# Splitting the first attention maxima on GpSimd, with one value product, two copies and one projection moved

## The chip, the cores and the metric

The kernel runs on eight cores of one Trainium2 chip. Each core takes half of the 512 positions of one of four sequences, and no core waits for another. The time is the device time of the slowest of the eight cores, in microseconds (us); lower is better. TensorE is written PE in the rows, VectorE DVE, ScalarE ACT, GpSimd POOL and SyncE SP; PEld is TensorE's loading of weights, and a name with a q behind it (SPq, ACTq) is that engine's own queue at work on issuing a transfer.

## The reference, cut to what matters

```
h = e[token ids]                                    # 4 x 512 x 256
x = layernorm(h)
q, k, v = x Wq', x Wk', x Wv'                       # 16 heads of 16
h = h + softmax(q k' / 16) v                        # attention, no mask
y = layernorm(h); y_prev = y one position earlier
r = sigmoid((mu_r y + (1 - mu_r) y_prev) Wr')
k = (mu_k y + (1 - mu_k) y_prev) Wk'
h = h + r * (relu(k)^2 Wv')
```

The weights Wq and Wk are scaled up, so the scores are large; the maximum of each row of scores has to be taken off before the exponential, and it has to be exact to more than bf16.

## The kernel before, in words

A core has 256 queries of its own (two tiles of 128), 512 keys (four tiles) and 16 heads. It gathers the rows of the table, normalises them, transposes them (`xnT`) and projects them. Queries and keys are cut into three bf16 parts (a first part on ScalarE, a second on VectorE, a third on GpSimd), and transfers put the parts into `q_stack` and `k_stack`, so that one bf16 product of a stack gives a score with the products of several parts added up.

The attention has two passes. In the first, `scores_for_max(n)` makes the scores of one head for 128 queries and `maximum(n)` reduces them on VectorE to a negative row maximum, for n from 0 to 31. Four heads make a group G (0 to 7). Each group's four maxima are then split in two bf16 halves (`m_part`: a cast, and a subtraction that gives the rest), transposed on TensorE (line 988), copied to `mT` on ScalarE (line 497) and sent by a transfer (`fill_maxima`, line 264) into two further rows of `q_stack`. In the second pass `scores_transposed(s, i)` (line 950) makes the scores with keys on the partitions and the maximum taken off by those two rows. Each step s does two heads, two steps a group; `exp` on ScalarE (line 577) and the weighted sums (line 970) follow. So step 0 needs the first group's transfer and step 2 the second group's.

Nothing plans the order. Each engine has its program written out by hand and runs it strictly in that order; semaphores tie the engines together. Eight maxima are taken ahead of step 0 (`AHEAD`). Between them stand a product for one row of the neighbouring half (`halo_s`), the transposition of group 0's maxima and the eight products of the values (`values`, line 890), by the table `VALUES_AFTER`. `SHARED` says where the transpositions stand; `AT_ONCE` lists those whose copy ScalarE makes ahead of the exponential of that step instead of behind it.

In the stretch that the change touches:

- VectorE splits the first group (`split_first`, lines 792 and 794) behind its maximum 3; GpSimd splits all other groups (`split_max`, lines 367 and 369), in a program that begins with the third parts of queries and keys (lines 342 to 385).
- SyncE issues, in this order: transfers of first and second parts, the wait for `mT` of group 0 and `fill_maxima(0)`, then eight transfers of parts into the two stacks (line 256), then the wait for `mT` of group 1 and `fill_maxima(1)`.
- ScalarE issues two of those transfers itself (lines 561 and 562) and then copies `mT` of group 0.
- At the front, TensorE transposes tile 3 of the normalised rows (line 871) and then projects tile 1 of the first keys (`project(K0A, 1)`, line 881), tiles 2 and 3 (`K0B`) and the rest.

Of the kernel before, what the change touches and what calls it, by code (L numbers as in the profile page):

```python
# [17 lines left out]
ALU = mybir.AluOpType  # L18
# [11 lines left out]
GH = 4  # L30
# [4 lines left out]
GROUPS = len(GROUP)  # L35
# [22 lines left out]

MASKED = 2
MASKED_TERMS = ((0, 0), (1, 0), (0, 1))  # L60
VALUES_AFTER = {(-1, 2): 3, (-1, 6): 3, (-1, 8): 2}
WQ, WK, WV, WR, WF, WO = range(6)
HALO = TQ
QUAD = 32
# [29 lines left out]
              ((2, MIDDLE), "halo_row", 0)]  # L94


AT_ONCE = [("mT", GROUPS - 2)]

SUMS_AT = ([range(0)] * 3 + [range(NT)] + [range(2 * (s % 2), 2 * (s % 2) + 2) for s in range(4, LEAD + 1)]
           + 2 * [range(NT), range(0)])  # L100
# [5 lines left out]
def build(nc, ids, e, w, mu, consts_in, out):  # L106
    ctx = ExitStack()
    with ctx:
# [143 lines left out]
        def fill(engine, c, is_k, part, slot, signal):  # L252

            stack, parts = (k_stack, k_part) if is_k else (q_stack, q_part)
            first = slot if slot < MAX_SLOTS else KM + slot - MAX_SLOTS
            engine.dma_start(stack[first:first + (D - 1) * MAX_SLOTS + 1:MAX_SLOTS, c * NH:(c + 1) * NH, :],  # L256
                             parts[:, c, part, :]
                             ).then_inc(signal, 16)
# [65 lines left out]
        def _(pool):  # L324
# [27 lines left out]
            def without_first_part(u, nth):  # L352
                whole, parts, rest = operands(u)
                pool.wait_ge(unit_out, u + 1)
                nc.gpsimd.tensor_tensor(rest, whole, parts[:, 0], ALU.subtract).then_inc(rest_ready, 1)

            def third_part(u, nth, signal):
                whole, parts, rest = operands(u)
                pool.wait_ge(rest_ready, nth)
                pool.wait_ge(part1_ready, u + 1)  # L360
                nc.gpsimd.tensor_tensor(parts[:, 2], rest, parts[:, 1], ALU.subtract).then_inc(signal, 1)
# [18 lines left out]
            fill(nc.gpsimd, 0, True, 2, 4, filled_pool)  # L380
            without_first_part(K1, 2)
            third_part(K1, 2, part2_late)
            without_first_part(Q1, 3)
            third_part(Q1, 3, part2_late)
            split_max(1)
# [67 lines left out]
        def _(act):  # L453
# [104 lines left out]
            for c in range(NC):  # L558
                nc.scalar.activation(halo_q_heads[:, c, :], consts[:, MASK0:MASK0 + QUAD], ACT.Copy,
                                     scale=halo_q[:, NC - 1 - c:NC - c]).then_inc(halo_heads_ready, 1)  # L560
            fill(nc.scalar, 1, False, 0, 1, filled_max_other[1])
            fill(nc.scalar, 1, True, 0, 2, filled_max_other[1])
            shared("mT", 0)
            shared("halo_s", 0)
            v_out(0)
            v_out(1)
# [45 lines left out]
        def _(dve):  # L612
# [173 lines left out]
                nc.vector.scalar_tensor_tensor(y[:, t, cols], gated[:, t, cols], 0.5, h2[:, t, cols],  # L786
                                               ALU.mult, ALU.add).then_inc(y_ready, 1)

            def split_first():
                nm = neg_max[:, 0:GH]  # L790
                dve.wait_ge(mx_reduced, GH)
                nc.vector.tensor_copy(m_part[:, 0, 0, :], nm).then_inc(m_first, 1)
                dve.wait_ge(m_first, 1)
                nc.vector.tensor_tensor(m_part[:, 0, 1, :], nm, m_part[:, 0, 0, :], ALU.subtract).then_inc(m_split, 1)

            for n in range(AHEAD):
                maximum(n)
                if n == 0:
                    dve.wait_ge(halo_q_ready, 1)
                    second_part(Q1)  # L800
                if n == GH - 1:
                    split_first()
                for kind, i in SHARED_AT[-1, n + 1]:
                    shared(kind, i)
            for s in range(STEPS):
# [44 lines left out]
        def _(pe):  # L850
# [215 lines left out]
            project(K0A, 0)  # L1066
            project(Q0, 1)
            transpose_norm(2)
            transpose_norm(3)
            project(K0A, 1)  # L1070
            project(K0B, 2)
            project(K0B, 3)
            halo_query(0)
# [9 lines left out]

            for n in range(AHEAD):
                scores_for_max(n)
                for kind, i in SHARED_AT[-1, n + 1]:
                    shared(kind, i)
                values_after((-1, n + 1))
# [108 lines left out]
```

## Time and profile before

| | us |
|---|---|
| median of 3 runs | 67.65 (67.61 to 68.33) |
| the profiled execution, its own time | 67.91 |
| its span, on the slowest core (1) | 66.1 |
| spans of cores 0 and 2 to 7 | 66.0, 65.4, 65.5, 65.6, 65.2, 65.6, 65.2 |
| busy on that core: TensorE, VectorE, ScalarE, GpSimd | 58.4, 45.3, 36.3, 30.0 |

The span goes from the first to the last instruction; the time is the device's and is 1.8 us longer. Busy TensorE is 88% of the span, yet no engine is busy all the time in every stretch, so what an edit is worth is read at its place: which wait ended last there.

### The profile page before, as it was taken

The page shows a single profiled execution, that of the slowest core. Times are in us where ns is not written, and L with a number is a line of the kernel's source. Part 1 is how long each engine was busy: PE and PEld are TensorE (multiplying, and loading weights), DVE is VectorE, ACT ScalarE, POOL GpSimd, SP SyncE. Part 2 cuts the span into 40 slices and gives each one's busy share as a digit, 9 for nine tenths or more (in the row PEclk, how much of TensorE's full clock was granted, in tenths as well). Part 3 has the DMA queues.
Part 4 walks back from the last instruction along what each step waited for, and adds up shares of the span by engine and source line. Part 5 has one row for each costly group of instructions (what it writes and reads, how often), then busy time and mean ns, then how long its engine had stood idle before and what let it go on. Part 6 is the DMA issues. An engine that isn't in the chain of part 4 may idle for free.

```text
span 66.1 us, 1791 instructions; the slowest of 8 cores (65.2 to 66.1 us)
## 1 busy us (share of the span) xinstructions
PE 58.4 (88%) x676; PEld 42.6 (64%) x676; DVE 45.3 (69%) x110; ACT 36.3 (55%) x80; POOL 30.0 (45%) x63
## 2 busy tenths in 40 slices
PE   0899988979999969989899999999989997998930
PEld 0899966779965155556457666666568964866820
DVE  3273791649996998598585777777866738937760
ACT  0070455486464035574486897975769768439400
POOL 5177882336988960202020184838688156030000
DMA  0485451145799993464050050400000000000022
GB/s 0 57 188 153 126 152 21 29 144 127 169 126 226 208 123 54 129 156 120 15 140 20 6 169 2 157 6 0 11 0 1 0 10 0 0 0 0 0 80 78
DMA packets 5194, 4.96 MB, mean 75 GB/s; under 512 B 978, under 2 KB 4210, under 8 KB 5186
## 3 DMA queue, kind: packets, MB, share of 16 engines
q1 hardware_dynamic: 4578, 3.81, 26.0%
q0 software_dynamic: 320, 0.85, 5.0%
q10 hardware_dynamic: 288, 0.20, 2.5%
q8 instruction: 5, 0.08, 0.6%
q14 instruction: 3, 0.02, 0.1%
HBM read 2.18 MB, written 0.26 MB: 37 GB/s over the span
## 4 chain that ended last, share of the span: by engine, by line
PE 53%; DMA 13%; DVE 9%; SPq 8%; POOL 6%; issue 5%; ACT 2%; DVEq 0%
PE ps_st L950 10%; PE ps_pv L970 8%; SPq L256 7%; DMA h_all<-e,id_c 6%; PE ps_mx L929 6%; POOL h_all L335 5%; DVE neg_max L664 4%; DMA id_i<-ids 3%; PE ps_bg L992 3%; PE ps_st L881 3%; DMA q_stack<-mT 3%; PE ps_mx L881 2%; PE ps_st L890 2%; PE ps_mx L917 2%; PE ps_st L1039 2%
## 5 line engine op out<-in xcount | busy, mean ns | idle before, releaser
L664 DVE TENSOR_REDUCE neg_max<-ps_mx 128x1 f32<-128x512 f32 x32 | 20.6, 685 | 5.7 <-PE ps_mx L929 5.6
L577 ACT ACTIVATE probs<-ps_st 128x1024 f32<-128x1024 f32 x16 | 16.2, 1022 | 3.2 <-PE ps_st L950 2.8
L856 PE MATMUL ps_mx<-ident_b 128*128 128x128 bf16 x94 | 8.4, 268 | 2.2 <-POOL ident_b L329 1.9
L950 PE MATMUL ps_st<-q_stack,k_stack 98*128 98x128 bf16 x128 | 9.6, 220 | 0.3 <-DMA q_stack<-mT 0.3
L929 PE MATMUL ps_mx<-k_stack,q_stack 96*128 96x512 bf16 (+1 forms) x30 | 9.4, 382 | 0.2
L856 PEld LDWEIGHTS ps_mx<-ident_b 128*128 128x128 bf16 x94 | 7.9, 126 | 2.5 <-POOL ident_b L329 1.9
L950 PEld LDWEIGHTS ps_st<-q_stack,k_stack 98*128 98x128 bf16 x128 | 8.0, 99 | 2.1 <-issue 1.3
L367 POOL CAST m_part<-neg_max 128x4 bf16<-128x4 f32 x7 | 1.3, 187 | 14.5 <-DVE neg_max L664 14.5
L970 PE MATMUL ps_pv<-probs,v_aug 128*32 128x128 f32 x192 | 7.5, 278 | 0.1
L970 PEld LDWEIGHTS ps_pv<-probs,v_aug 128*32 128x32 f32 x192 | 4.6, 109 | 2.6 <-issue 2.0
L335 POOL DMA_INDIRECT h_all<-e,id_c x4 | 4.1, 1023 | 2.4 <-DVE id_c L621 1.6
L929 PEld LDWEIGHTS ps_mx<-k_stack,q_stack 96*128 96x128 bf16 (+1 forms) x30 | 2.6, 96 | 3.2 <-DVE neg_max L664 2.4
L497 ACT COPY mT<-ps_bg 8x128 bf16<-8x128 bf16 x7 | 1.7, 250 | 5.0 <-PE ps_bg L988 5.0
L411 POOL TENSOR_TENSOR rden<-sums,minus_one 128x4 f32<-128x4 f32 x4 | 4.1, 1019 | 0.7 <-ACT sums L500 0.7
L890 PE MATMUL ps_st<-wT,xnT 128*128 128x256 f32 x16 | 4.2, 392 | 0.0
L629 DVE BATCH_NORM_STATS2 stats<-h_all 128x6 f32<-128x256 f32 x4 | 1.7, 426 | 3.0 <-DMA h_all<-e,id_c 3.0
L890 PEld LDWEIGHTS ps_st<-wT,xnT 128*128 128x128 f32 x16 | 2.9, 189 | 0.7 <-issue 0.2
L342 POOL TENSOR_TENSOR rstd<-mean_var,half 128x1 f32<-128x1 f32 x4 | 2.2, 595 | 2.4 <-DVE mean_var L634 2.4
L458 ACT ACT_TABLE_LOAD x1 | 1.3, 1283 | 3.5 <-DVE known L623 3.5
L650 DVE TENSOR_SCALAR q_masked<-q_part,consts 128x256 bf16<-128x256 bf16 x2 | 3.0, 1502 | 0.0
L992 PE MATMUL ps_bg<-ident,pvT 128*128 128x128 f32 x8 | 2.5, 318 | 0.5 <-ACT pvT L491 0.5
L423 POOL TENSOR_TENSOR rstd<-mean_var,half 128x1 f32<-128x1 f32 x2 | 1.1, 562 | 3.5 <-DVE mean_var L751 3.5
(153 smaller groups left out, 104.9 us busy)
## 6 DMA issues: line engine op xcount, KB each, us to landing
wT<-w SPq DMA_DIRECT2D x6, 256.0 KB, 2.7
k_stack<-k_part SPq DMA_DIRECT2D x9, 128.0 KB, 3.3
q_stack<-q_part SPq DMA_DIRECT2D x10, 64.0 KB, 2.3
k_stack<-k_part POOLq DMA_DIRECT2D x2, 128.0 KB, 3.6
k_stack<-k_part ACTq DMA_DIRECT2D x1, 128.0 KB, 5.4
q_stack<-mT SPq DMA_DIRECT2D x8, 2.0 KB
out<-y SPq DMA_DIRECT2D x1, 128.0 KB, 1.7
out<-y SPq DMA_DIRECT2D x2, 64.0 KB, 1.6
```

The lines of the kernel that those rows point to most:

```text
L256: engine.dma_start(stack[first:first + (D - 1) * MAX_SLOTS + 1:MAX_SLOTS, c * NH:(c + 1) * NH, :], parts[:, c, part, :]).then_inc(signal, 16)
L335: nc.gpsimd.indirect_dma_start(h_all[:, t, :], None, e, bass.IndirectOffsetOnAxis(ap=id_c[:, t:t + 1], axis=0)).then_inc(gathered[t], 16)
L411: nc.gpsimd.tensor_tensor(rden[:, G, :], heads[:, :, D], minus_one[:], ALU.pow).then_inc(rden_pool, 1)
L577: nc.scalar.activation(probs[:, first:first + PAIR].rearrange("p h t q -> p (h t q)"), ps_st[s % 2][:].rearrange("p h t q -> p (h t q)"), ...
L664: nc.vector.tensor_reduce(neg_max[:, n:n + 1], ps_mx[n % 2][:], AX.X, ALU.max, negate=True).then_inc(mx_reduced, 1)
L856: mm(bank[:, 0:P], ident_b[:], ident_b[:], start=True, stop=True)
L881: last = mm(unit_bank[u][:, tile * P - t0:(tile + 1) * P - t0 + extra], wT[:, m, k, c * P:(c + 1) * P], xnT[:, k, tile * P:(tile + 1) * P ...
L890: last = mm(v_bank[t // 2][:, (t % 2) * C:(t % 2 + 1) * C], xnT[:, c, own(t)], wT[:, WV, c, :], start=(c == 0), stop=(c == NC - 1))
L929: mm(ps_mx[n % 2][:], q_stack[0:rows, head, own(t)], k_stack[0:rows, head, :], start=True, stop=True).then_inc(mx_ready, 1)
L950: last = mm(ps_st[s % 2][:, i, kt, :], k_stack[0:KS + NM, g * GH + h, own(kt)], q_stack[0:KS + NM, g * GH + h, own(t)], start=True, stop=True)
L970: last = mm(pv_bank[G][h * VW:(h + 1) * VW, :], v_aug[:, kt, g * GH + h, :], probs[:, (G % 2) * GH + h, kt, :], start=(kt == 0), stop=(kt ...
L992: last = nc.tensor.transpose(ps_bg[:, 0:P], pvT[:, i % 2, :], ident[:])
```

## The change

It changes five things.

1. VectorE's `split_first` is gone. GpSimd runs `split_max(0)` in its place, between the third part of the second keys (K1) and the rest of the second queries (Q1).
2. On TensorE one of the eight value products moves from behind the transposition of group 0's maxima to ahead of it (`VALUES_AHEAD`, behind the scores of head 5).
3. ScalarE copies `mT` of group 0 ahead of its two transfers instead of behind them.
4. ScalarE copies `mT` of group 1 ahead of the exponential of step 0 instead of behind it (`AT_ONCE`).
5. On TensorE `project(K0A, 1)` stands ahead of `transpose_norm(3)` instead of behind it.

```diff
-VALUES_AFTER = {(-1, 2): 3, (-1, 6): 3, (-1, 8): 2}
+VALUES_AHEAD = {GH + 1: 1}
+VALUES_AFTER = {(-1, 2): 3, (-1, 6): 2, (-1, 8): 2}
...
-AT_ONCE = [("mT", GROUPS - 2)]
+AT_ONCE = [("mT", 1), ("mT", GROUPS - 2)]
...
             without_first_part(K1, 2)
             third_part(K1, 2, part2_late)
+            split_max(0)
             without_first_part(Q1, 3)
             third_part(Q1, 3, part2_late)
             split_max(1)
...
+            shared("mT", 0)
             fill(nc.scalar, 1, False, 0, 1, filled_max_other[1])
             fill(nc.scalar, 1, True, 0, 2, filled_max_other[1])
-            shared("mT", 0)
             shared("halo_s", 0)
...
-            def split_first():
-                nm = neg_max[:, 0:GH]
-                dve.wait_ge(mx_reduced, GH)
-                nc.vector.tensor_copy(m_part[:, 0, 0, :], nm).then_inc(m_first, 1)
-                dve.wait_ge(m_first, 1)
-                nc.vector.tensor_tensor(m_part[:, 0, 1, :], nm, m_part[:, 0, 0, :], ALU.subtract).then_inc(m_split, 1)
...
-                if n == GH - 1:
-                    split_first()
...
             transpose_norm(2)
+            project(K0A, 1)
             transpose_norm(3)
-            project(K0A, 1)
             project(K0B, 2)
...
             for n in range(AHEAD):
                 scores_for_max(n)
+                for _ in range(VALUES_AHEAD.get(n, 0)):
+                    values(*next(of_values))
                 for kind, i in SHARED_AT[-1, n + 1]:
                     shared(kind, i)
                 values_after((-1, n + 1))
```

How the order on two engines stands before and after follows. The line numbers of the changed kernel are a few lower on TensorE and one higher on GpSimd. First GpSimd, from the first keys' third part to the split of the second group (`k_rest` and `q_rest` are what the first part leaves); before:

```order
L350 TENSOR_TENSOR k_part<-k_rest,k_part 128x512
L256 DMA k_stack<-k_part 16x8x512
L355 TENSOR_TENSOR k_rest<-k_full,k_part 128x512
L361 TENSOR_TENSOR k_part<-k_rest,k_part 128x512
L355 TENSOR_TENSOR q_rest<-q_full,q_part 128x256
L361 TENSOR_TENSOR q_part<-q_rest,q_part 128x256
L367 CAST m_part<-neg_max 128x4
L369 TENSOR_TENSOR m_part<-neg_max,m_part 128x4
```

and now:

```order
L351 TENSOR_TENSOR k_part<-k_rest,k_part 128x512
L257 DMA k_stack<-k_part 16x8x512
L356 TENSOR_TENSOR k_rest<-k_full,k_part 128x512
L362 TENSOR_TENSOR k_part<-k_rest,k_part 128x512
L368 CAST m_part<-neg_max 128x4
L370 TENSOR_TENSOR m_part<-neg_max,m_part 128x4
L356 TENSOR_TENSOR q_rest<-q_full,q_part 128x256
L362 TENSOR_TENSOR q_part<-q_rest,q_part 128x256
L368 CAST m_part<-neg_max 128x4
L370 TENSOR_TENSOR m_part<-neg_max,m_part 128x4
```

A cast and a subtraction of the first group have come in ahead of the two instructions on the second queries. Next TensorE from the masked scores of heads 0 and 1 to the step's last value products (L929 or L922 are scores for maxima, L988 or L981 the transposition of the split maxima, L890 or L883 values); before:

```order
L917 MATMUL ps_mx<-k_part,q_masked 128x512 x6
L890 MATMUL ps_st<-wT,xnT 128x256 x3
L929 MATMUL ps_mx<-k_stack,q_stack 128x512 x2
L998 MATMUL ps_pv<-k_full,halo_q_heads 32x512 x2
L929 MATMUL ps_mx<-k_stack,q_stack 128x512 x2
L988 MATMUL ps_bg<-ident_b,m_part 8x128
L890 MATMUL ps_st<-wT,xnT 128x256 x3
L929 MATMUL ps_mx<-k_stack,q_stack 128x512 x2
L890 MATMUL ps_st<-wT,xnT 128x256 x2
```

and now:

```order
L910 MATMUL ps_mx<-k_part,q_masked 128x512 x6
L883 MATMUL ps_st<-wT,xnT 128x256 x3
L922 MATMUL ps_mx<-k_stack,q_stack 128x512 x2
L991 MATMUL ps_pv<-k_full,halo_q_heads 32x512 x2
L922 MATMUL ps_mx<-k_stack,q_stack 128x512 x2
L883 MATMUL ps_st<-wT,xnT 128x256
L981 MATMUL ps_bg<-ident_b,m_part 8x128
L883 MATMUL ps_st<-wT,xnT 128x256 x2
L922 MATMUL ps_mx<-k_stack,q_stack 128x512 x2
L883 MATMUL ps_st<-wT,xnT 128x256 x2
```

One of the three value products behind the transposition stands ahead of it. Last, TensorE at the front (L871 or L864 transpose the normalised rows, two instructions a tile; L881 or L874 project, two instructions a tile; `ps_bg` takes the first queries, `ps_mx` the first keys); before:

```order
L881 MATMUL ps_mx<-xnT,wT 128x128 x2
L881 MATMUL ps_bg<-xnT,wT 128x128 x2
L871 MATMUL ps_st<-ident,xn 128x128 x4
L881 MATMUL ps_mx<-xnT,wT 128x128 x6
L898 MATMUL ps_pv<-xnT,wT 128x1 x2
```

and now:

```order
L874 MATMUL ps_mx<-xnT,wT 128x128 x2
L874 MATMUL ps_bg<-xnT,wT 128x128 x2
L864 MATMUL ps_st<-ident,xn 128x128 x2
L874 MATMUL ps_mx<-xnT,wT 128x128 x2
L864 MATMUL ps_st<-ident,xn 128x128 x2
L874 MATMUL ps_mx<-xnT,wT 128x128 x4
L891 MATMUL ps_pv<-xnT,wT 128x1 x2
```

Two of the six products of the first keys have come in between the transpositions of tiles 2 and 3.

## Rows read from the trace of the kernel before

**Rows 1.** The page: its first line, and the chain that ended last, by engine.

```profile
span 66.1 us, 1791 instructions; the slowest of 8 cores (65.2 to 66.1 us)
...
PE 53%; DMA 13%; DVE 9%; SPq 8%; POOL 6%; issue 5%; ACT 2%; DVEq 0%
```

**Rows 2.** The chain of waits in order of time: start us, us, engine, tile, line.

```profile
19.84 1.29 PE ps_st L890 x6
...
21.49 1.30 DVE neg_max L664 x2
...
22.82 0.18 DVE m_part L792
...
23.02 0.58 DVE m_part L794
...
23.73 0.23 PE ps_bg L988
...
23.99 0.26 ACT mT L497
...
24.27 0.67 SPq L264
...
24.98 0.55 SPq L256
...
29.34 0.58 SPq L256
...
29.97 1.87 DMA q_stack<-mT
...
31.89 0.62 PE ps_st L950 x8
```

**Rows 3.** Timeline of PE at step 2: start, us, operation, [idle before it, releaser].

```profile
31.89 0.62 PE L950 MATMUL ps_st<-q_stack,k_stack 98*128 98x128 bf16 x8 [0.33 <-DMA q_stack<-mT]
```

**Rows 4.** Timeline of POOL, 22.9 to 27.7 us.

```profile
22.91 0.67 POOL L355 TENSOR_TENSOR q_rest<-q_full,q_part 128x256 f32<-128x256 f32 x1
...
27.16 0.18 POOL L367 CAST m_part<-neg_max 128x4 bf16<-128x4 f32 x1 [2.84 <-DVE neg_max L664]
27.42 0.20 POOL L369 TENSOR_TENSOR m_part<-neg_max,m_part 128x4 bf16<-128x4 f32 x1
```

**Rows 5.** Timeline of PE, ACT and POOL at the front, 13.6 to 16.7 us.

```profile
13.64 0.44 PE L871 MATMUL ps_st<-ident,xn 128*128 128x128 f32 x2 [0.34 <-DVE xn L640]
...
13.92 1.50 PE L881 MATMUL ps_mx<-xnT,wT 128*128 128x128 f32 x12
...
14.12 0.37 ACT L469 COPY xnT<-ps_st 128x256 f32<-128x256 f32 x1
...
14.56 0.37 ACT L474 CAST k_part<-ps_mx 128x256 bf16<-128x256 f32 x1
...
15.30 0.66 POOL L355 TENSOR_TENSOR q_rest<-q_full,q_part 128x256 f32<-128x256 f32 x1 [0.39 <-ACT q_full L479]
...
15.46 0.37 ACT L474 CAST k_part<-ps_mx 128x256 bf16<-128x256 f32 x1 [0.25 <-PE ps_mx L881]
...
16.12 0.55 POOL L256 DMA_DIRECT2D k_stack<-k_part  x1 [0.16 <-issue]
```

**Rows 6.** Core 2, timeline of PE at the same place of the program.

```profile
12.50 0.60 PE L871 MATMUL ps_st<-ident,xn 128*128 128x128 f32 x4
```

**Rows 7.** Timeline of ACT, 21 to 33.6 us.

```profile
21.05 0.61 ACTq L256 DMA_DIRECT2D k_stack<-k_part  x1
...
27.10 0.58 ACT L484 COPY v_aug<-ps_st 128x512 f32<-128x512 f32 x1 [1.46 <-PE ps_st L890]
...
32.55 1.02 ACT L577 ACTIVATE probs<-ps_st 128x1024 f32<-128x1024 f32 x1 [0.69 <-PE ps_st L950]
```

**Rows 8.** The page's DMA issues: tile, queue, count, KB each, us to landing.

```profile
k_stack<-k_part ACTq DMA_DIRECT2D x1, 128.0 KB, 5.4
```

**Rows 9.** Timeline of PEld: the weight load of head 12's scores.

```profile
29.71 0.09 PEld L929 LDWEIGHTS ps_mx<-k_stack,q_stack 48*128 48x128 bf16 x1 [0.47 <-DVE neg_max L664]
```

## The prediction

> **What bounds the kernel now.** I read the page's first line and its chain by engine, then the chain of waits in order of time, then the timelines of the engines that the chain passes, then the other cores. Of the 66.1 us span 53% of the chain is TensorE and 8% is SyncE issuing transfers [rows 1]. The chain of waits shows where SyncE comes in, and the reader is to see one unbroken run there [rows 2]: VectorE's maxima of heads 2 and 3 end at 22.79; its split of the first group follows, cast at 22.82 and subtraction at 23.02, and ends at 23.60; TensorE transposes at 23.73; ScalarE copies at 23.99, done at 24.25; SyncE issues the first maxima at 24.27, then eight transfers of parts, the first at 24.98 and the last from 29.34, and the second maxima at 29.97; these land, and step 2's scores start at 31.89. From 24.25 to 31.89 are 7.64 us in which SyncE only goes through its list. TensorE had stood idle for 0.33 us by then [rows 3], so the rest of the program (head scores, transposition and step 0 and 1) was ready for step 2 at 31.56.
>
> So step 2 starts at the later of two times: the first copy of maxima plus 7.64 (Sync's list), and TensorE's own readiness. Most of TensorE's 53% of the chain lies behind 31.89, so a shift of step 2 goes to the end unless a later wait takes it back.
>
> **The change, part by part.** The sum is made against the profiled execution, 67.91 us with a span of 66.1; the median of the three runs is 0.26 lower, 67.65.
>
> *The split on GpSimd.* It takes the place that the second queries' rest has now, 22.91 [rows 4]. By then the four maxima are there (22.79). A split on GpSimd takes 0.46 from the start of its cast to the end of its subtraction, 27.16 to 27.62 [rows 4]. It ends at 22.91 + 0.46 = 23.37, against 23.60: 0.23 sooner. What is pushed back by 0.46 on GpSimd are the two third-part instructions of the second queries and the split of the second group, which waited 2.84 us for its maxima [rows 4]: covered; without that cover it would be 0.46 on the second copy, which Sync does not ask for before 29.97.
>
> Here a rule and the row part. The row gives a subtraction on GpSimd 0.20 us and the one on VectorE 0.58, which ended with GpSimd's instruction from 22.91 to 23.58 [rows 2, 4]. The Trainium skill, page GPSIMD Engine Reference, section Engine selection, says the contrary of what is done here: elementwise work with two inputs belongs on VectorE, and GpSimd is about twice as slow at it. By that rule the split would lose and not win; what that gives is a rival below. I take the row.
>
> *VectorE without the split.* It is free 0.78 us sooner (22.82 to 23.60). That moves its maxima 4 to 7, not Sync's list. It counts towards TensorE's readiness.
>
> *The value product ahead.* Three value products take 1.29 us, so one takes 0.43 [rows 2]. It fills part of the time in which TensorE waits for the split; head 5's scores start when maximum 3 is there, 22.79, and I estimate them at half a value product, 0.22. 22.79 + 0.22 + 0.43 = 23.44, about when the split reaches TensorE (23.37 plus the 0.13 from 23.60 to 23.73, 23.50). Cost: nothing to 0.1. It leaves 0.43 less behind the transposition, again for readiness.
>
> *The projection ahead of the last transposition.* TensorE waits 0.34 us for tile 3's rows [rows 5]. Twelve records of projections take 1.50, so the four of this one take 0.5; they start when the transposition of tile 2 is through and end about when tile 3 comes. I expect the transposition of tile 3 to slip by 0 to 0.1. Behind it ScalarE copies at 14.12 to 14.49 and could then cast the first keys at once; it began at 14.56, since the projection stood behind the transposition. The next key block ended 0.25 us later than ScalarE wanted it [rows 5], and GpSimd, whose first long instruction began at 15.30 behind ScalarE's work, then waited 0.16 for that block's first part [rows 5]. The gain for GpSimd's whole row, down to its third part of K1 and so to the split, lies between 0 (tile 3 slips, the waits move elsewhere) and 0.26 (0.10 + 0.16). I take 0.15, the middle leaning up, since no idle time stands ahead of the instruction at 22.91 [rows 4]. The maxima have to be 0.15 sooner too; TensorE reaches heads 2 and 3 sooner by up to 0.2, unless the stacks' transfers land later than that.
>
> This part helps only cores whose last gathered rows came late, as on the slowest one. Core 2 transposes both tiles in one go, without a pause [rows 6]; there the projection pushes tile 3 back by up to 0.4 and the copies behind it by about 0.15. Its span is 65.4 against 66.1, and it wins the 0.23 as well, so such cores don't become the slowest.
>
> *ScalarE.* Its copy of the first maxima waits for TensorE before and after, so it follows the split. Its two issues of 0.61 each [rows 7] now come behind the copy, ahead of work that ends before a wait of 1.46 us for TensorE [rows 7]: 1.22 in 1.46, covered; without that cover the exponential of step 0 would be late. The copy of the second maxima comes ahead of that exponential and may hold it back by 0.8; the exponential of step 2 waits 0.69 us for its scores [rows 7], so 0.69 of that is covered, and the 0.1 left would fall on ScalarE behind step 2's scores, where the chain does not pass [rows 2]. It also brings nothing, since Sync is still at its list: 29.97 - 0.38 = 29.59, a good microsecond past that copy.
>
> *The sum.* Sync's list starts 0.23 + 0.15 = 0.38 sooner; readiness moves by 0.38 or more (0.38 for the transposition, up to 0.43 for the product) from 31.56. Step 2 at 31.89 - 0.38 = 31.51; execution 67.91 - 0.38 = 67.53, on the median 67.27. I forecast **67.3 us**. With the unknowns at their ends: 0.23 - 0.1 = 0.13 to 0.49 less, 67.16 to 67.52.
>
> **Rivals.**
>
> 1. *The front gives nothing*: the waits of 0.25 and 0.16 only move. Then 0.23 remains, 67.65 - 0.23 = 67.42. For it: ScalarE's order is untouched and tile 3's copy still stands ahead of the first keys' cast. Chance 0.20.
>
> 2. *ScalarE's transfers land late, and it gets slower.* They are what head 12 waits for. Now the larger lands 5.4 us after its issue [rows 8], at 21.05 + 5.4 = 26.45, well ahead of head 12 at 29.71 [rows 9]. Issued behind the copy it starts at about 23.87 + 0.02 + 0.61 = 24.5. Readiness is 31.56 - 29.71 = 1.85 behind head 12, so it decides from a landing time of 5.55 us on (24.5 + 5.55 + 1.85 = 31.9, where step 2 starts now). With 5.8, a little over the row, step 2 starts at 32.15, 0.26 later than now: 67.9. Against it: Sync's list has by then barely begun again, and with 5.4 it is still 0.14 sooner than now. The Trainium skill, DMA: Bandwidth & Descriptors, section Issuing engines are not separate DMA queues, has the transfers of all issuing engines interleave on the same 16 engines; by that a transfer from ScalarE would not queue up behind Sync's list, which lowers this chance, and it would get no engines of its own. Chance 0.10.
>
> 3. *GpSimd is slow at it*: a subtraction takes twice VectorE's 0.58, 1.16. The split ends at 22.91 + 0.26 + 1.16 = 24.33, 0.73 late, 68.4. Against it: 0.20 in the rows. Chance 0.03. This is what the rule of Engine selection in the Trainium skill (GPSIMD Engine Reference) would make of the edit.
>
> 4. *More than Sync's list is shortened.* Were the eight issues quicker, step 2 would be free down to readiness: 31.56 - 0.38 - 0.43 = 30.75, 1.14 sooner, 66.5; half of that 67.1. Against it: from the first to the last of the eight they come at one pace, (29.97 - 24.98) / 8 = 0.62. Chance 0.07.
>
> 5. *Nothing arrives*: step 2 moves and a later wait, at the maxima of the last heads, takes it back: 67.65. Against it: that wait hangs on scores behind step 2. Chance 0.08.
>
> The forecast keeps 0.52. A measurement of this kernel can tell about 1%, 0.68 us, from no change. The range from 66.95 to 67.85 holds the forecast, rivals 1 and 5, and half each of rivals 2 and 4: some 0.88 by the list, which leaves room for what the list misses. Faster by over 1%, below 66.97: 0.09 (most of rival 4 and a little of the forecast). Slower by over 1%, above 68.33: 0.05 (rival 3 and a little of rival 2). Within 1%: 0.86.
>
> **What the changed profile would show.** Right: the cast of the first maxima on GpSimd at 22.7 to 22.9 and its subtraction of 0.2; Sync's first maxima at 23.8 to 24.1, the second 5.7 later; step 2's scores still waiting for the transfer, now for 0.6 to 1 us, as TensorE is ready earlier still; no idle time ahead of tile 3's transposition on the slowest core. Wrong: head 12 waiting for ScalarE's transfer (rival 2); a long subtraction (rival 3); eight issues at another pace (rival 4); step 2 no longer waiting for the second maxima, which would mean that TensorE's readiness is late and the change has taken the wait over.

## The result and the profile after

| | before, same chip | changed |
|---|---|---|
| median, us (lowest to highest) | 67.97 (67.61 to 69.01), 5 executions | **69.67** (69.07 to 70.57), 5 executions |
| ratio changed / before | | **1.020**, 95% interval 1.014 to 1.026 |
| changed kernel again, in a later set | 68.31, 17 executions | 69.07, 8 executions; 1.014 (1.006 to 1.023) |

The forecast was 67.3, between 66.95 and 67.85. The kernel got slower by about 2%. The profiled execution took 69.07 with a span of 67.3. (The intervals leave out executions that the comparison takes for disturbed; the counts of cores further down take all executions, since this disturbance is what they count.)

The page of the changed kernel: its first line, its row of the granted TensorE clock in tenths by slices of the span, and its chain by engine.

```profile
span 67.3 us, 1791 instructions; the slowest of 8 cores (65.2 to 67.3 us)
...
PEclk9999999999999999999856999999999999999999
...
PE 62%; DMA 11%; SPq 8%; DVE 4%; ACT 4%; issue 4%; POOL 2%; DVEq 0%
```

TensorE's share of the chain rose from 53% [rows 1] to 62%, and there is a row that the page of before did not have: the granted clock fell for some slices. The chain of waits of this core (4), in the columns of [rows 2], shows where.

```profile
22.58 0.63 PE ps_st L883 x2
...
23.68 0.67 SPq L265
...
24.39 0.55 SPq L257
...
28.91 0.60 SPq L257
...
29.55 1.89 DMA q_stack<-mT
...
31.49 0.62 PE ps_st L943 x8
...
33.17 0.88 PE ps_st L943 x8
...
34.90 1.87 PE ps_pv L963 x32
...
36.81 0.55 PE ps_st L943 x8
```

Down to step 2 it is the same run as in [rows 2]: one transfer of maxima, eight of parts, the second maxima, step 2 at 31.49. Behind it eight products of scores take 0.88, and again 0.55 from 36.81 on; 32 of weighted sums take 1.87. The stretch between is at half speed. The windows of core 4 say the same (length, then busy time and count of PE, PEld, DVE, ACT and POOL, then the granted clock, the DMA share and GB/s); the last fence is core 0 at the same place of the program.

```profile
31.00:33.00 2.00, 1.51 (x14) 0.80 (x14) 0.67 (x2) 0.85 (x1) 0.00 (x0) 1.00 0.24 30
33.00:34.00 1.00, 1.00 (x11) 0.90 (x10) 0.75 (x2) 0.53 (x2) 0.18 (x1) 0.62 0.59 221
34.00:35.00 1.00, 1.00 (x7) 0.17 (x8) 0.49 (x1) 0.92 (x1) 0.21 (x2) 0.50 0.00 0
36.00:37.00 1.00, 1.00 (x22) 0.68 (x15) 0.00 (x0) 0.17 (x2) 0.00 (x0) 0.68 0.00 0
```

```profile
34.00:35.00 1.00, 1.00 (x34) 0.87 (x33) 1.00 (x2) 0.64 (x1) 0.15 (x1) 1.00 0.00 0
```

From 34 to 35 us core 4 did 7 matmuls at a granted clock of 0.50 (1.2 GHz), core 0 did 34 others at 1.00 (2.4 GHz). What stood ahead is the same on both: the longest pause that TensorE has in the program's middle, now 0.94 to 0.96 us where [rows 3] had 0.33. Core 4, then core 0, timeline of PE; then the span and mean granted clock of three cores:

```profile
31.49 0.62 PE L943 MATMUL ps_st<-q_stack,k_stack 98*128 98x128 bf16 x8 [0.96 <-DMA q_stack<-mT]
```

```profile
31.35 0.62 PE L943 MATMUL ps_st<-q_stack,k_stack 98*128 98x128 bf16 x8 [0.94 <-DMA q_stack<-mT]
```

```profile
core 0: 65.5 us, clock 0.999
...
core 2: 67.0 us, clock 0.975
...
core 4: 67.3 us, clock 0.975
```

Two of eight cores fell (2 and 4), both behind that pause, and both end 1.0 us or more behind every other core. The time is that of the slowest core, so one of eight is enough. I call a core *hit* when its mean clock over an execution is under 0.985; the others show 0.994 to 1. In the five executions of the changed kernel 12 of 40 cores were hit and none of the five was without one; hit cores have a median span of 67.3, the others 65.6: a fall costs 1.7 us here and 1.5 in the later set (67.2 against 65.7).

The second half of the result is that cores that are not hit gained nothing: 65.6 is what unhit cores of the kernel before have too (65.5). The table is worked out from the timelines of PE and SP of all eight cores, one profiled execution each: medians, in us from the start of the masked scores (L917, now L910), which takes a core's late gather out.

| us from the masked scores | before | changed |
|---|---|---|
| first maxima's transposition starts | 5.35 | 5.40 |
| SyncE issues the first maxima | 5.88 | 5.94 |
| SyncE issues the second maxima | 11.58 | 11.65 |
| TensorE ready for step 2 | 13.27 | 12.78 |
| step 2 starts | 13.47 | 13.51 |
| pause ahead of step 2 | 0.17 | 0.81 |

SyncE's list, which was to start 0.38 sooner, starts where it did. Only TensorE's readiness moved, by 0.49, and that became pause. In the kernel before, TensorE waits a second time, for the split ahead of the first transposition, by 0.50 to 0.52 on all eight cores; here on core 1:

```profile
23.73 0.22 PE L988 MATMUL ps_bg<-ident_b,m_part 128*8 128x128 bf16 x1 [0.51 <-DVE m_part L794]
```

In the changed kernel the value product fills that wait. So TensorE's two pauses of about 0.5 and 0.17 have become one of 0.81.

### The profile page after: what moved, and what is told of

It is laid out like the page before. It is cut to its first block, busy times and chain, and to the rows that moved or that the text cites. A ratio compares the mean times of both kernels' runs of the same rounds, so it can differ in the third digit from the quotient of the medians.

```text
span 67.3 us, 1791 instructions; the slowest of 8 cores (65.2 to 67.3 us)
## 1 busy us (share of the span) xinstructions
PE 59.5 (88%) x676; PEld 42.8 (64%) x676; DVE 44.6 (66%) x108; ACT 36.2 (54%) x80; POOL 30.4 (45%) x65
## 4 chain that ended last, share of the span: by engine, by line
PE 62%; DMA 11%; SPq 8%; DVE 4%; ACT 4%; issue 4%; POOL 2%; DVEq 0%
PE ps_st L943 10%; PE ps_pv L963 10%; PE ps_mx L922 8%; SPq L257 7%; DMA h_all<-e,id_c 5%; PE ps_mx L874 3%; PE ps_bg L985 3%; PE ps_st L883 3%; DMA q_stack<-mT 3%; PE ps_st L874 3%; DMA id_i<-ids 2%; PE ps_bg L874 2%; PE ps_st L864 2%; DVE neg_max L666 2%; PE ps_mx L910 2%
## 5 line engine op out<-in xcount | busy, mean ns | idle before, releaser
L922 PE MATMUL ps_mx<-k_stack,q_stack 96*128 96x512 bf16 (+1 forms) x30 | 9.8, 398 | 0.2
L849 PE MATMUL ps_mx<-ident_b 128*128 128x128 bf16 x94 | 7.6, 257 | 1.9 <-POOL ident_b L330 1.9
L849 PEld LDWEIGHTS ps_mx<-ident_b 128*128 128x128 bf16 x94 | 7.4, 119 | 2.1 <-POOL ident_b L330 1.9
L963 PE MATMUL ps_pv<-probs,v_aug 128*32 128x128 f32 x192 | 8.4, 302 | 0.1
L963 PEld LDWEIGHTS ps_pv<-probs,v_aug 128*32 128x32 f32 x192 | 5.2, 119 | 3.3 <-issue 2.6
L922 PEld LDWEIGHTS ps_mx<-k_stack,q_stack 96*128 96x128 bf16 (+1 forms) x30 | 2.6, 99 | 2.8 <-DVE neg_max L666 2.5
L883 PE MATMUL ps_st<-wT,xnT 128*128 128x256 f32 x16 | 4.4, 398 | 0.0
L883 PEld LDWEIGHTS ps_st<-wT,xnT 128*128 128x128 f32 x16 | 2.8, 189 | 1.1 <-issue 0.7
L343 POOL TENSOR_TENSOR rstd<-mean_var,half 128x1 f32<-128x1 f32 x4 | 2.3, 563 | 2.2 <-DVE mean_var L636 2.2
L460 ACT ACTIVATE h_known<-h_all,known 128x256 f32<-128x256 f32 x2 | 1.0, 508 | 3.5 <-DMA h_all<-e,id_c 3.5
```

Of the source, the lines that this page charges most:

```text
L849: mm(bank[:, 0:P], ident_b[:], ident_b[:], start=True, stop=True)
L883: last = mm(v_bank[t // 2][:, (t % 2) * C:(t % 2 + 1) * C], xnT[:, c, own(t)], wT[:, WV, c, :], start=(c == 0), stop=(c == NC - 1))
L922: mm(ps_mx[n % 2][:], q_stack[0:rows, head, own(t)], k_stack[0:rows, head, :], start=True, stop=True).then_inc(mx_ready, 1)
L963: last = mm(pv_bank[G][h * VW:(h + 1) * VW, :], v_aug[:, kt, g * GH + h, :], probs[:, (G % 2) * GH + h, kt, :], start=(kt == 0), stop=(kt ...
```

## The experiments

**The theory:** the edits make TensorE ready sooner and leave SyncE's list in place, so the pause ahead of step 2 grows; behind a longer pause the granted clock falls to half on some cores. **Rivals:** ScalarE's later transfers or its copy ahead of the exponential cost the time; or the clock falls by itself, whatever the pause. Twelve runs followed, in three sets of four, each set on one chip together with the kernel before. The clock's base rate is the kernel before: 34 of 600 cores hit in 75 executions (9 of 232, 16 of 232, 9 of 136 in the three sets).

### 1. Fill the pause

```diff
@@ after, scores_transposed
+                if s == 2 and i == 0:
+                    pe.wait_ge(exp_done, s - 1)
+                    keep_warm(12, st_bank[0])
```

> The changed kernel with twelve 128x128 matrix products of an identity, whose result nobody reads, in TensorE's pause ahead of step 2's scores (0.66 to 0.96 us on the eight cores of the changed kernel's profile); they wait for the exponential of step 0, long done, and so fill the pause without moving anything else. Theory (the longer pause, after which the granted clock fell to 0.5 for some 3.3 us on cores 2 and 4, cost those cores 1.6 us): no core's granted clock falls behind step 2, and the time goes from 69.7 to between 67.2 and 67.7 us. Rival 1 (ScalarE's later copies and fills, or the second maxima ahead of its exponential, cost the time): the time stays at 69 us or more, whatever the clock does. Rival 2 (the clock falls by itself, whatever the program does there): one or two cores of the profile are still at 0.975 or less.

Measured: ratio 1.002 (0.997 to 1.007), median 68.47 of 12; 5 of 96 cores hit, the base rate. On core 0 twelve products stand where the pause was and step 2 starts when it did (the changed kernel: 31.35):

```profile
30.35 0.84 PE L849 MATMUL ps_st<-ident_b 128*128 128x128 bf16 x12
31.36 0.62 PE L946 MATMUL ps_st<-q_stack,k_stack 98*128 98x128 bf16 x8 [0.17 <-DMA q_stack<-mT]
```

The profiled execution has one hit core (3), and not behind step 2: its clock is low from about 11.7 to 15.1 us, behind the pause of the front in which TensorE waits for gathered rows:

```profile
9.64 0.62 PE L864 MATMUL ps_st<-ident,xn 128*128 128x128 f32 x2 [1.36 <-ACT xn L466]
```

So the 2% go when the pause goes, with ScalarE's edits still in: the first rival falls as an explanation of the 2%. My 67.2 to 67.7 was missed: I had still counted on a gain elsewhere in the change, and there is none. One core at 0.975 is also what the second rival foretold, but its fall is at the front and the share is the base rate; falls at the front stay.

### 2. Lengthen the pause of the kernel before

```diff
@@ before, SyncE
+            nc.sync.dma_start(spare[...], q_part[:, 1, 1, :]).then_inc(spared, 16)
             sp.wait_ge(taken["mT"], 2)
             fill_maxima(nc.sync, 1)
```

> The kernel before with one more transfer of the size of a second maxima's fill, to a tile that nobody reads, on SyncE's list ahead of the transfer of the second maxima; all else stays. It makes that transfer, and so step 2, later by one issue (about 0.6 us by SyncE's own rows), and TensorE's pause ahead of step 2 longer by the same: 0.6 to 1.0 us in place of 0 to 0.4. Theory: on at least one core of the profile the granted clock falls behind step 2, and the time is 69.2 to 70.4 us (0.6 for the issue, 1.6 for the clock on the hit core). Rival 1 (the other edits cost the time): 0.6 us and no more, 68.0 to 68.5 us, no core below 0.98. Rival 2: the clock falls as seldom as in the kernel before.

Measured: 69.69, ratio 1.019 (1.013 to 1.026); median pause 0.74; 10 of 56 cores hit, in every one of 7 executions, as expected. The kernel before, with none of the edits, became as slow as the changed one by a longer pause; step 2 itself is 0.51 later (13.98), so the rest is the clock. Its profiled core 2 was hit twice, behind the pause of the front and behind that of step 2; timeline of PE, then windows:

```profile
9.74 0.62 PE L874 MATMUL ps_st<-ident,xn 128*128 128x128 f32 x2 [1.55 <-ACT xn L467]
...
33.45 0.62 PE L953 MATMUL ps_st<-q_stack,k_stack 98*128 98x128 bf16 x8 [0.96 <-DMA q_stack<-mT]
```

```profile
12.00:14.00 2.00, 2.00 (x11) 2.00 (x11) 0.85 (x3) 0.78 (x2) 0.55 (x1) 0.50 0.50 137
...
33.00:35.00 2.00, 1.55 (x14) 0.80 (x14) 0.67 (x2) 0.89 (x1) 0.00 (x0) 1.00 0.22 51
...
36.00:38.00 2.00, 2.00 (x30) 1.29 (x32) 1.29 (x2) 0.89 (x1) 0.20 (x1) 0.50 0.00 0
```

### 3. Lengthen the pause of the changed kernel

The same added transfer, in the changed kernel.

> The changed kernel with one more transfer to a tile that nobody reads on SyncE's list ahead of the second maxima's, which makes the pause ahead of step 2 some 0.6 us longer: 1.3 to 1.6 us. Theory: more cores are hit than in the changed kernel, 40 in a hundred or more, in every run; 70 to 71.5 us, of which 0.6 us are the issue itself. Rival (the falls do not hang on the pause): the share of hit cores stays as in the changed kernel, and only the 0.6 us are added.

Measured: 71.44, ratio 1.053 (1.041 to 1.064); median pause 1.36; 45 of 56 cores hit, seven of eight in the profiled execution. Core 0 stayed at 0.50 from 33 to almost 40 us (mean 0.951 over the execution); core 4 had as long a pause and was the one that did not fall. Timeline of PE on core 0, a window of it, and core 4:

```profile
32.13 0.62 PE L946 MATMUL ps_st<-q_stack,k_stack 98*128 98x128 bf16 x8 [1.44 <-DMA q_stack<-mT]
```

```profile
36.00:38.00 2.00, 2.00 (x34) 1.51 (x33) 1.10 (x2) 0.41 (x1) 0.00 (x0) 0.50 0.00 0
```

```profile
32.70 0.62 PE L946 MATMUL ps_st<-q_stack,k_stack 98*128 98x128 bf16 x8 [1.43 <-DMA q_stack<-mT]
```

### 4. The changed kernel again

> The changed kernel, as it is, beside the others of this set: what share of its cores is hit on the same chip as theirs and as the kernel before. Theory: every run or nearly every run has a hit core, 20 to 40 in a hundred cores against 4 to 7 in the kernel before; 69 to 70.5 us. Rival (the falls of the first look were the state of that chip at that time): 4 to 7 in a hundred, and 67.6 to 68.3 us.

Measured: 69.07, ratio 1.014 (1.006 to 1.023), 17 of 64 cores hit, every one of 8 executions; the kernel before beside it 9 of 136. The rival by which the falls belong to the chip is dead: beside each other on one chip the two kernels differ by a factor of four in hit cores. The profiled execution of this set has no fall behind step 2, though its pauses there are 0.72 to 0.91; its one hit core (7) fell at the front, from about 11.5 to 14.9 us.

### 5. No value product ahead

```diff
-VALUES_AHEAD = {GH + 1: 1}
-VALUES_AFTER = {(-1, 2): 3, (-1, 6): 2, (-1, 8): 2}
+VALUES_AHEAD = {}
+VALUES_AFTER = {(-1, 2): 3, (-1, 6): 3, (-1, 8): 2}
```

> The changed kernel with the value product back behind the transposition of the first maxima (none ahead, three again at the later place); the split stays on GpSimd. By the changed kernel's rows on core 1 the split ends at 23.21 us and the value product holds the transposition to 23.63. Theory: the transposition now starts 0.02 us behind the split's end, SyncE's list and step 2 start some 0.3 to 0.4 us earlier, and TensorE, which has the product still before it, is ready no earlier; the pause ahead of step 2 shrinks from 0.66 to 0.96 us to some 0.3 to 0.6 us. Unhit cores end 0.3 us earlier than the changed kernel's, and the clock falls on fewer cores (of the changed kernel's 40 core executions 12 were hit, of the kernel before 9 of 232): 67.3 to 68.3 us. Rival 1 (ScalarE's order or the exponential behind the second maxima costs the time): 69 us or more. If the value product cost nothing, as the prediction took it, then step 2 starts where the changed kernel's does.

Measured: 68.02, ratio 0.995 (0.989 to 1.000), 2 of 96 cores hit. From the masked scores: transposition at 5.12 (changed 5.40, before 5.35), second maxima 11.37, step 2 13.28, pause 0.41; unhit cores 65.4. In the changed kernel's core 1 the split is over at 23.21 and TensorE is still at the product until 23.63; POOL, then PE:

```profile
23.01 0.20 POOL L370 TENSOR_TENSOR m_part<-neg_max,m_part 128x4 bf16<-128x4 f32 x1
```

```profile
23.00 0.70 PE L883 MATMUL ps_st<-wT,xnT 128*128 128x256 f32 x2
23.63 0.22 PE L981 MATMUL ps_bg<-ident_b,m_part 128*8 128x128 bf16 x1
```

Without it TensorE waits for the split, as it should if the split is what counts; core 1 of this version:

```profile
22.65 0.22 PE L981 MATMUL ps_bg<-ident_b,m_part 128*8 128x128 bf16 x1 [0.27 <-POOL m_part L370]
...
30.82 0.62 PE L943 MATMUL ps_st<-q_stack,k_stack 98*128 98x128 bf16 x8 [0.36 <-DMA q_stack<-mT]
```

The product costs the list 0.28 us, a little more than the split on GpSimd gives (5.35 to 5.12, 0.23).

### 6. The split back on VectorE

`split_max(0)` is taken out of GpSimd's program and `split_first` stands in VectorE's again; the product stays ahead.

> The changed kernel with the split of the first maxima back on VectorE; the value product stays ahead of the transposition. Theory: with the product there the split on GpSimd earned little; back on VectorE the transposition starts within 0.2 us of the changed kernel's, the pause ahead of step 2 is as long as there (0.6 us or more on most cores) and the time is about as much, 69.0 to 70.2 us. If the split was worth its 0.39 us at the transposition, step 2 starts 0.3 to 0.4 us later and the pause is longer still: 69.5 us or more. A rival by which GpSimd's split slows what stands behind it there would give under 68.5 us.

Measured: 68.55, ratio 1.002 (0.996 to 1.007), 6 of 96 hit. The transposition is at 5.40, as expected: with the product ahead it is the same to the list who splits. The time was expected at 69 or more and is not. What I had left out is readiness: 13.19 in place of 12.78, pause 0.42. VectorE at the split begins its next maxima later (core 5 of both, whose masked scores start at 18.05 and 17.75; this version, then the changed kernel again):

```profile
22.69 0.58 DVE L795 TENSOR_TENSOR m_part<-neg_max,m_part 128x4 bf16<-128x4 f32 x1
...
23.97 2.47 DVE L665 TENSOR_REDUCE neg_max<-ps_mx 128x1 f32<-128x512 f32 x4
```

```profile
22.86 1.27 DVE L666 TENSOR_REDUCE neg_max<-ps_mx 128x1 f32<-128x512 f32 x2
```

From the masked scores that is 5.92 against 5.11, 0.81 later. The median of 68.55 lies next to the 68.5 that the rival named (GpSimd's split slows what stands behind it); against the rival, the second group's transposition starts at 9.09 in the changed kernel and at 9.50 here (medians), so what stands behind the split came sooner with it on GpSimd.

This version also shows what the subtraction costs VectorE alone. On seven cores it took 0.54 to 0.58 and ended with GpSimd's instruction on `q_rest`, as in [rows 2, 4]. On core 2 it began between two instructions of GpSimd, and took 0.16, as on three cores of the versions of the kernel before in 2 and 8 to 11; the cast ahead of it took 0.68 here and ended with GpSimd's instruction:

```profile
23.11 0.16 DVE L795 TENSOR_TENSOR m_part<-neg_max,m_part 128x4 bf16<-128x4 f32 x1
```

So GpSimd, with 0.20, is not the faster engine at this. What the move saves is VectorE's wait beside GpSimd's long instruction.

### 7. ScalarE's two edits undone

```diff
-AT_ONCE = [("mT", 1), ("mT", GROUPS - 2)]
+AT_ONCE = [("mT", GROUPS - 2)]
...
-            shared("mT", 0)
             fill(nc.scalar, 1, False, 0, 1, filled_max_other[1])
             fill(nc.scalar, 1, True, 0, 2, filled_max_other[1])
+            shared("mT", 0)
```

> The changed kernel with both edits of ScalarE undone: its two fills are issued ahead of the first maxima's copy again, and the second maxima are copied behind the exponential of step 0. GpSimd's split, the value product ahead and the order of the projections stay. Theory: TensorE is ready as early and SyncE's list stands as in the changed kernel, so the pause (0.6 to 1.0 us), the share of hit cores (20 to 40 in a hundred) and the time (69 to 70.5 us) stay. Rival 1 (ScalarE's order costs the time): 67.3 to 68.3 us, hit cores as in the kernel before.

Measured: 68.93, ratio 1.006 (0.999 to 1.012), 6 of 96 hit. Neither side foresaw this. Step 2 starts where it does in the changed kernel (13.54 against 13.57), so ScalarE's order costs the path nothing, against the rival; yet the pause is 0.45 and the falls are at the base rate, against my expectation. TensorE's idle time is now in two places; core 5, this version, then the changed kernel again:

```profile
26.14 0.61 PE L943 MATMUL ps_st<-q_stack,k_stack 98*128 98x128 bf16 x8 [0.17 <-DMA q_stack<-mT]
...
31.23 0.62 PE L943 MATMUL ps_st<-q_stack,k_stack 98*128 98x128 bf16 x8 [0.44 <-DMA q_stack<-mT]
```

```profile
25.86 0.61 PE L943 MATMUL ps_st<-q_stack,k_stack 98*128 98x128 bf16 x8
...
31.33 0.62 PE L943 MATMUL ps_st<-q_stack,k_stack 98*128 98x128 bf16 x8 [0.80 <-DMA q_stack<-mT]
```

Step 0's scores wait for the first maxima here (0.19 in the median of the cores); in the changed kernel they do not. The first maxima are issued at 23.63 here and at 23.69 there. ScalarE's larger transfer is issued at 20.36 here and took 5.5 us, so it was under way until about 25.9; there it is issued at 24.07, behind the maxima. From 23 to 24 us the busy share of the DMA engines on this core is 1.14 here and 0.04 there. That ScalarE's transfers hold up the first maxima fits this, and was not tested by itself. Of the 0.36 by which the pause is shorter, 0.19 has moved to step 0; where the rest went is not shown.

### 8 to 11. The second maxima earlier on SyncE's list

```diff
@@ SyncE, two places up
+            sp.wait_ge(taken["mT"], 2)
+            fill_maxima(nc.sync, 1)
             sp.wait_ge(part2_late, 2)
             fill(nc.sync, 1, False, 2, 5, filled[1])
             fill(nc.sync, 1, True, 2, 4, filled[1])
-            sp.wait_ge(taken["mT"], 2)
-            fill_maxima(nc.sync, 1)
```

With one place up the two lines stand between the last two fills. Two places up in the changed kernel:

> The changed kernel with the transfer of the second maxima moved two places up SyncE's list, ahead of the last two fills of the second part of k. It is issued some 1.2 us earlier, or as soon as ScalarE's copy of the second maxima is there (27.6 to 27.7 us), so that step 2 waits for TensorE's own work or little more. Theory: the pause ahead of step 2 is under 0.4 us on most cores, no clock falls, and step 2 stands some 0.6 us ahead of the changed kernel's: 66.7 to 67.3 us, under the kernel before. Rival 1 (ScalarE's order costs the time): 68.5 us or more. A third way: the two fills behind it are late, and the first products that read all of the second part's stack wait for them in place of step 2; the pause then moves and the time is between 67.5 and 69.5 us.

Measured: ratio 0.992 (0.986 to 0.998), but a median of 69.13 over all 12, with 10 of 96 hit; executions without a hit core have 67.49. Step 2 starts at 12.71 with no pause, and on cores 1 to 3 the third way of the expectation shows 2.6 to 2.8 us later, here on core 2:

```profile
33.20 0.59 PE L922 MATMUL ps_mx<-k_stack,q_stack 96*128 96x512 bf16 x2 [0.55 <-DMA k_stack<-k_part]
```

The forecast of 66.7 to 67.3 was missed: the pause had moved. No core of the profiled execution fell, so that the other executions' falls stand behind this pause is argued and not shown.

The same in the kernel before:

> The kernel before with the same move on SyncE's list, the transfer of the second maxima ahead of the last two fills. Theory: the pause of 0.33 us ahead of step 2 on the profiled core goes, and the time is 67.2 to 67.6 us, no clock falls; that is more than the version with the other edits by the 0.4 us in which they make TensorE ready earlier. Rival 1 (the other edits cost time): this version is under the one with them by 0.5 us or more.

Measured: 67.91, ratio 0.997 (0.993 to 1.001), 5 of 96 hit, no pause at step 2 (13.13); executions without a hit core 67.56, against 67.88 of before: the direction expected, too small to be told, and the 67.2 to 67.6 were missed. Its median is 1.2 under that of the changed kernel with the same move (69.13), which is the sign that the rival of the other edits' cost named. But the executions without a hit core are level, 67.56 and 67.49, so what differs is the hit cores and not the work on the path.

One place up in the changed kernel:

> The changed kernel with the transfer of the second maxima moved one place up SyncE's list, ahead of the last fill only. With two places up the pause of step 2 was gone, but on some cores the first product that reads the second part's stack waited 0.33 to 0.55 us for the last fill, 1.2 us behind. With one place step 2 starts some 0.6 us ahead of the changed kernel's, its pause is 0.1 to 0.35 us, and the later pause is under 0.2 us since the last fill is issued at the same time and step 2 stands later. Theory: few falls of the clock, about as many as in the kernel before; 67.3 to 67.8 us. Rival 1 (the other edits cost time): 68.5 us or more. Rival 2 (the clock falls as often whatever the pause): 69 us or more.

Measured: ratio 0.993 (0.988 to 0.998), median 68.21, 5 of 96 hit; step 2 at 12.93, with pauses of at most 0.18 there and none at the later place. The falls are those of the base rate, as expected, but the 67.3 to 67.8 were missed; the profiled fall (core 5) is at the front, from about 11.4 to 14.8 us.

One place up and no product ahead:

> Both edits: no value product ahead of the transposition, and the transfer of the second maxima one place up SyncE's list. Theory: the list stands 0.3 us earlier from the first maxima on and the transfer 0.6 us more, so step 2 waits for TensorE's own work; no pause over 0.3 us is left between the scores' start and the end of the fills, and the clock falls as seldom as in the kernel before or less. Unhit cores' median 64.9 to 65.3 us against 65.6 of the changed kernel and 65.5 of the kernel before; 67.2 to 67.6 us, the fastest of all. Rival 2: 68.5 us or more.

Measured: 67.38 (67.11 to 68.13), ratio **0.989** (0.983 to 0.996), none of 48 cores hit, step 2 at 12.85, unhit cores 65.0. And again, in the third set:

> The version without the value product ahead and with the second maxima's transfer one place up SyncE's list, again, beside the changed kernel on the same chip. Theory: without a pause over 0.3 us ahead of step 2 the cores are hit as seldom as those of the kernel before or less (up to 6 in a hundred), mostly by the pause of the front; 67.1 to 67.8 us, 0.4 to 0.8 us under the kernel before. If its six executions without a hit core were luck, 10 in a hundred or more are hit and the median is over 68.3 us.

Measured: 67.31, ratio **0.989** (0.982 to 0.996), none of 48 hit. This beats both kernels by about 1% and 2.5 to 3%. The transfer is out of its chain; page, chain by engine, and the chain of core 1 at step 2, where scores follow the second transposition directly:

```profile
PE 77%; DVE 9%; issue 6%; POOL 3%; ACT 2%; POOLq 0%; DVEq 0%
```

```profile
31.25 0.15 PE ps_bg L981
31.40 0.55 PE ps_st L943 x8
```

### The runs together

| kernel | median pause at step 2 | hit cores | median span of unhit cores |
|---|---|---|---|
| no product, one place up (both runs) | 0 | 0 of 96 | 65.0 |
| changed, one place up | 0 | 5 of 96 | 65.1 |
| before, two places up | 0 | 5 of 96 | 65.3 |
| changed, pause filled | 0 | 5 of 96 | 65.8 |
| before | 0.17 | 34 of 600 | 65.5 |
| changed, no product ahead | 0.41 | 2 of 96 | 65.4 |
| changed, split on VectorE | 0.42 | 6 of 96 | 65.7 |
| changed, ScalarE undone | 0.45 | 6 of 96 | 65.6 |
| before, transfer added | 0.74 | 10 of 56 | 65.9 |
| changed (both runs) | 0.81 | 29 of 104 | 65.6, 65.7 |
| changed, transfer added | 1.36 | 45 of 56 | 66.1 |

The pauses are those of the eight cores of one profiled execution each (two where both runs are named); the hit cores are of all executions. (Two places up in the changed kernel, 10 of 96, has its pause elsewhere and is left out.) Up to a median pause of 0.45 us no share stands above that of the kernel before, 6 in a hundred; at 0.74, 0.81 and 1.36 it is 18, 28 and 80, whichever edits make the pause. The traces place the falls accordingly: behind the pause of step 2 stand 2 of the 16 profiled cores of the changed kernel, 1 of 8 of the kernel before with the transfer added, 7 of 8 of the changed one with it, and none of the 80 of all others. For the executions without a trace the place is inferred from the counts. What stays open: why of two cores with pauses of 0.94 and 0.96 one falls and the other not, and whether 0 of 96 against the 34 of 600 of before (some 5 in 96), with the pause of the front in both, is more than luck.

## Why the prediction was wrong

- *The bound was right.* Step 2 starts at the later of SyncE's list and TensorE's readiness, and the list decided: step 2 still waited for the second maxima. In the kernel before that holds for five cores; on cores 2, 4 and 6 the timeline shows no wait ahead of step 2, so an earlier list had less to give there than on core 1 of [rows 3].
- *The split on GpSimd was right in its size*: minus 0.23 was said, and without the product ahead the transposition moves from 5.35 to 5.12. The subtraction took 0.20 on GpSimd. Rival 3, which took twice VectorE's 0.58, is out. The Trainium skill's rule (GPSIMD Engine Reference, Engine selection), by which GpSimd takes about twice VectorE's time, does not hold in that size for this case's 128x4: 0.20 against 0.16 where VectorE did not wait (experiment 6). But the prediction's 0.58 was VectorE's wait beside GpSimd and not the price of its subtraction.
- *The value product ahead was mis-sized: the first step that failed.* "Nothing to 0.1" was said and 0.28 measured. I took a third of 1.29 [rows 2], 0.43, from products that follow each other; alone, ahead of the transposition, it took 0.63, from 22.58 to 23.21. It also began later: I put head 5's scores at 0.22 behind maximum 3, and on core 1 they ended 0.37 behind it (22.63 to 23.00). With that the product ends behind the split and not with it, and the 0.23 are spent. It alone brings the sum of 0.38 down to 0.10, about the front's share.
- *The front*: of the 0.15 nothing can be told on the median core; the masked scores start at 17.86 before and at 17.79 and 17.76 in the two profiles of the changed kernel, which is less than the cores of one execution differ among themselves. By the split of core 1 it was there on a late core: the split ended at 23.21, 0.39 sooner than 23.60 [rows 2], against 0.38 said. So rival 1 (the front gives nothing) does not explain the miss. The upper bound of 0.26 was weaker than it looked: the 0.16 in it was read as GpSimd's wait for a first part, and the row [rows 5] has it as "issue", with no wait named.
- *ScalarE's moves were costed at nothing*, and for the list that is so: the larger transfer landed in 3.3 us, and rival 2, the one that ended slower, is dead. The eight issues kept their pace, (29.55 - 24.39) / 8 = 0.65 against 0.62, so rival 4 is out, and no later wait took a gain back (rival 5), since step 2 did not move. But ScalarE's moves shape TensorE's pause, by 0.36 (0.45 against 0.81).
- *Readiness and the pause were foreseen, and their price was not: the step that gave the wrong sign.* The prediction says that step 2 will wait "now for 0.6 to 1 us, as TensorE is ready earlier still", and takes this waiting for free. It measured 0.66 to 0.96 on the eight cores. Idle time of an engine that is not the bottleneck costs nothing only if the engine then goes on at the same speed. Here 29 of 104 cores were hit, at 1.5 to 1.7 us each, where the rate of the kernel before would give six, and the slowest core sets the time. The Trainium skill, TensorE: Matmul & The Clock Gate, section HAM oscillation — how this bites in real kernels, tells of a kernel whose TensorE waits for a transfer in each round of its loop and is throttled behind each wait. This case's traces agree in kind: the pause ahead was a wait for a transfer on core 4 of the changed kernel (0.96) and on core 0 with the transfer added (1.44). The waits told of there are longer, and the fall here does not follow each wait. That section was to be weighed against [rows 3] as a rival that ends slower, and I left it out.

## What to carry to other kernels

On a path that one engine's list of issues sets, making another engine ready sooner only lengthened its pause here; move the awaited transfer up the list first, and then shorten the rest. When TensorE's pause grows, price it as a chance of half clock behind it on each core, and with eight cores count the slowest: 29 hit cores in 104 left no execution without one. The price of an operation that is moved away from its like is not its share of the group's time: take it from a row where it stands alone.

## What the hardware showed that was not expected

- The fall need not come at once: step 2 of core 4 started at 31.49 and ran its first 1.5 us at a granted clock of 1.00 (a window of 31 to 33 us), and the low stretch followed, from about 33.2 to 36.6. So the slow instructions there are not those that waited. Of the ten falls that the traces place at step 2, nine began 0.9 to 2.5 us behind its start; the tenth (core 2 of the changed kernel with the transfer added) began about 31.5, still in the pause, which ended at 31.86.
- Pauses in two places were cheaper than one. With ScalarE's edits undone the medians are 0.45 and 0.19 and 6 of 96 cores were hit; in the kernel before they are 0.17 and about 0.5 and 34 of 600 were; with one pause of 0.81 it was 29 of 104.
- VectorE's subtraction of 128x4 took 0.16 where it began between two of GpSimd's instructions, and 0.54 to 0.58 where it began beside a running one, and then it ended with that one (experiment 6).
- The kernel before pays too: 34 of its 600 cores were hit. In four profiled executions, none of them of that kernel as it stands, a fall could be placed at the front, behind pauses of 0.81 to 1.55 us for gathered rows.
